# Rotary queries and keys of a retention layer: the swapped copy made by transfers inside SBUF instead of by a second projection

## The chip, the cores and the metric

The program runs on one core of one Trainium2 chip. The metric is the device time of one execution in microseconds (us). A core has TensorE (PE, matmuls into PSUM), VectorE (DVE), ScalarE (ACT), GpSimd (POOL) and SyncE (SP, which here only issues DMA transfers). The engines run on their own and meet at semaphores; each works through its own list in order, so an instruction that waits holds up all that stand behind it on that engine.

## The reference

Two layers of a model run one after the other on `x` of 8 sequences by 64 tokens by 256 channels: cross attention with a feed-forward part, retention, a mixture of two kinds of experts, and then the same three kinds of block again in other forms. The change lies in the retention of layer 0:

```python
def rot(x):                                   # 4 heads of 64 channels
    x1, x2 = jnp.split(x, 2, axis=-1)         # 32 and 32 channels
    return jnp.concatenate([x1 * cos - x2 * sin, x2 * cos + x1 * sin], axis=-1)
q1, k1 = apply_rotary(x @ Wq, x @ Wk)
attn = einsum(q, k) * D                       # D: decay by distance, causal; one chunk of 64 tokens
o = einsum(attn, v); o = rmsnorm(o, gn_weight); g = silu(x @ Wg)
return (o * g) @ Wo
```

Beside it the mixture of layer 0 needs four thresholds: the k-th smallest and k-th largest magnitude of two weight matrices of 256 by 1024 (and of their biases). These do not depend on `x`.

## The kernel before

The 512 tokens are four tiles of 128 (`t` = 0 to 3) and two halves (`h`, 256 tokens each). Activations are turned (channels on the 128 partitions) for a projection; a turned half is 128 partitions by 2 by 256. Channel 32 to 63 of a head lies on another block of 32 partitions than channel 0 to 31, so the rotation needs each block of 32 partitions of q and k beside its neighbour. The kernel before gets that neighbour from TensorE: beside `bq` and `bk` (projections with `rq_w` and `rk_w`) it computes `bqs` and `bks` with the same weights with columns swapped (`rqs_w`, `rks_w`). VectorE multiplies `bq` by the cosines (`straight`) and `bqs` by the signed sines (`swapped`), both out of PSUM, and GpSimd adds the two (`b_qk` counts these sums, four in all).

The thresholds are found bit by bit in 31 search steps that are laid between the other work. One step is a chain over three engines: VectorE compares three arrays with the candidate (L1433, three instructions behind the small `cand` L1376, `nbias` L1381 and `below` L1431) while ScalarE takes a fourth (L1018, a Sign with a running sum); TensorE counts the masks (`cnt`, L553, 48 matmuls of one column) ; VectorE copies the count out (L1447, L1449); TensorE sums over partitions (`tot`, L559); VectorE takes the next bit from it (L1370) and compares again. `search()` stands once for a `cnt` and once for a `tot` in the order of every engine.

`job_order()` lists the PSUM jobs in TensorE's order; job number i uses bank i modulo 8, so each job waits until the eighth before it has been read out. The order of each engine's work is written by hand, with the same names: `bT` turns a half, `bv` and `bg` are the value and gate projections of one tile, `bS` scores, `bO` outputs, `bOT` turned outputs, `bwo` the output projection, `cT` the start of the next block. ScalarE reads out `bv` (L1100), `bg` (L1103, a Silu, for which it loads another table and then loads the old one back, L1131) and `bO` (L1109, L1110). VectorE multiplies scores by the decay (L1654), sums squares (L1659), applies the norm and the gate (L1664, L1666). GpSimd multiplies the gates by the gain (L1984, four instructions, one per tile), behind its four sums (L1978).

Of the kernel before, what the change touches and what calls it, by code (L numbers as in the profile page):

```python
# [51 lines left out]
P = 128  # L52
# [3 lines left out]
NH = 2  # L56
# [28 lines left out]
def job_order():  # L85
# [49 lines left out]
    def scored(t):  # L135
        out.extend([("bS", t, hp) for hp in range(2)])

    def retained(t):
        out.extend([("bO", t, bp) for bp in range(2)])

    out.append(("bT", 0))
    out.extend([(n, 0) for n in ("bq", "bqs", "bk", "bks")])
# [5 lines left out]
    out.append(("bT", 1))  # L148
# [5 lines left out]
    out.append(("bq", 1))  # L154
    search()
    retained(0)
    out.append(("bqs", 1))
    search()
    retained(1)
    for n in ("bk", "bks"):  # L160
        out.append((n, 1))
        search()
    for t in range(2, 4):
        out.append(("bv", t))
        search()
    out.append(("bOT", 0))
    scored(2)
    scored(3)
    out.append(("bOT", 1))
    retained(2)  # L170
# [77 lines left out]
def _build(nc, A, out, ctx):  # L248
# [100 lines left out]
    b_wq, b_wqs, b_wk, b_wks = (part(RB, 512 * i, 2, 256) for i in range(4))  # L349
# [91 lines left out]
    def _(sp):  # L441
        def load(dst, name, src=None):
            sp.dma_start(dst, A[name] if src is None else src).then_inc(S("ld_" + name), 16)
# [21 lines left out]
        load(b_wqs, "rqs_w")  # L465
        load(b_wk, "rk_w")
        load(b_wks, "rks_w")
# [12 lines left out]
        load(d_wo, "xo_w")  # L480
        finished(sp, ("bwo", 1))
# [19 lines left out]
    def _(pe):  # L501
        parts = [0]

        def loaded(*names):
            for n in names:
                pe.wait_ge(S("ld_" + n), 16)
# [239 lines left out]
        b_w = {"bq": b_wq, "bqs": b_wqs, "bk": b_wk, "bks": b_wks}  # L746
        loaded("rq_w", "rqs_w", "rk_w", "rks_w")
# [9 lines left out]
        b_turned(1)  # L757
        for t in range(2, 4):
            retention_input("bg", t)
            search()  # L760
        retention_scores(0)
        retention_scores(1)
        fm(("bq", 1), b_wq, 0, FT, half[1])
        search()
        retention_outputs(0)
        fm(("bqs", 1), b_wqs, 0, FT, half[1])
        search()
        retention_outputs(1)
        for n in ("bk", "bks"):
            fm((n, 1), b_w[n], 0, FT, half[1])  # L770
            search()
        for t in range(2, 4):
            retention_input("bv", t)
            search()
        retention_turned(0)
        retention_scores(2)
        retention_scores(3)
        retention_turned(1)
        retention_outputs(2)
# [204 lines left out]
    def _(act):  # L984
# [143 lines left out]
        search()  # L1128
        gate(2)
        gate(3)  # L1130
        act.preload_act_table_set(TABLE)  # L1131
        search()
        outputs_b(0)
        search()
        outputs_b(1)
        search()
        root(0)
        values(2)
        root(1)
        values(3)  # L1140
        search()
        act.activation(w_size[0], w1f, ACT.Abs).then_inc(S("w_sizes"), 1)
        turned_b(0)
# [128 lines left out]
    def _(dve):  # L1272
# [346 lines left out]
        def straight(n, dst, h):  # L1619
            ps = finished(dve, (n, h)).rearrange("p (c m s) -> p c m s", c=2, s=SQ)  # L1620
            for c in range(2):
                ins = dve.tensor_tensor(dst[:, c, half[h]].rearrange("p (m s) -> p m s", s=SQ), ps[:, c],
                                        over(rot[:, 0, :], 4), ALU.mult)
            ins.then_inc(taken((n, h)), 1)

        def swapped(n, turned, h):
            ps = finished(dve, (n, h)).rearrange("p (m s) -> p m s", s=SQ)
            y = turned[:, tiles[h], :].rearrange("p t (m s) -> p (t m) s", s=SQ)
            dve.tensor_tensor(y, ps, over(rot[:, 1, :], 8), ALU.mult).then_inc(taken((n, h)), 1)
# [15 lines left out]
        swapped("bqs", Y, 0)  # L1645
        straight("bk", FK, 0)
        swapped("bks", Z, 0)
# [31 lines left out]
        for _ in range(6):  # L1679
            search()  # L1680
        decayed(0)
        decayed(1)
        search()
        straight("bq", FV, 1)
        search()
        swapped("bqs", Y, 1)
        search()
        straight("bk", FK, 1)
        squares(0)
        search()  # L1690
        swapped("bks", Z, 1)
        squares(1)
        search()
        gated(0)
        search()
        gated(1)
        decayed(2)
        decayed(3)
        squares(2)
# [229 lines left out]
    def _(pool):  # L1929
# [44 lines left out]
        for h in range(NH):  # L1974
            for b, dst, turned in (("bqs", FV, Y), ("bks", FK, Z)):
                written(pool, (b, h))
                d = dst[:, :, half[h]]
                pool.tensor_tensor(d, d, turned[:, tiles[h], :], ALU.add)\  # L1978
                    .then_inc(S("b_qk"), 1)
# [109 lines left out]
```

## Time and profile before

| | us |
|---|---|
| median of 3 runs | 636.58 (636.48 to 643.29) |
| the profiled execution | 637.22 |
| its span in the trace | 635.4 |
| busy: TensorE | 563.4 (89%) |
| busy: VectorE | 450.0 (71%) |
| busy: ScalarE | 270.7 (43%) |
| busy: GpSimd | 143.6 (23%) |

The profiled execution is 1.8 us longer than its span and 0.6 us above the median. A busy share is a mean over stages with different limits. Times in the rows are counted from the start of the span; the retention takes about 176 to 250 us.

### The profile page before, as it was taken

The numbers are of one execution on the slowest core, as the hardware profiler recorded it, in microseconds if no ns is written. First come the engines' busy times: TensorE is split into PE (matmuls) and PEld (weight loads), VectorE is DVE, ScalarE is ACT, GpSimd is POOL, SyncE is SP. The second block draws the span as 40 slices with busy tenths as digits, with TensorE's granted clock in tenths as the row PEclk, the third lists the DMA queues.
The fourth block names the chain that finished last, engine by engine and source line by source line (L and its number), as shares of the span: only waits on it lengthen the run. The fifth ranks groups of instructions, "written<-read, shape, count | busy, mean of one in ns | idle before, by whom it ended". The sixth has DMA issues, their size and how long they took to land.

```text
span 635.4 us, 12848 instructions
## 1 busy us (share of the span) xinstructions
PE 563.4 (89%) x5102; PEld 492.1 (77%) x5102; DVE 450.0 (71%) x1183; ACT 270.7 (43%) x563; POOL 143.6 (23%) x151
## 2 busy tenths in 40 slices
PE   5799999789998877899897899997899958899997
PEld 4578988668875655788686788887789958689987
DVE  3877687878574866546984678767786944998873
ACT  3345566424335744465221644452234211635351
POOL 0232322300010310000002667852000000445320
PEclk9969999769999977779999999999799977899999
DMA  8930000000020002100008100000010000232101
GB/s 291 411 126 2 2 2 2 3 1 1 2 67 1 1 2 55 31 1 3 2 0 349 49 2 0 2 2 2 0 68 2 2 3 0 68 123 77 67 1 34
DMA packets 8395, 29.43 MB, mean 46 GB/s; under 512 B 1808, under 2 KB 3472, under 8 KB 6032
## 3 DMA queue, kind: packets, MB, share of 16 engines
q1 hardware_dynamic: 8336, 28.61, 12.5%
q8 instruction: 41, 0.67, 0.4%
q14 instruction: 18, 0.15, 0.1%
HBM read 28.08 MB, written 0.52 MB: 45 GB/s over the span
## 4 chain that ended last, share of the span: by engine, by line
PE 69%; DVE 20%; ACT 5%; issue 4%; POOL 1%; DMA 0%; SPq 0%; DVEq 0%; ACTq 0%
PE psum L541 19%; PE psum L522 14%; PE psum L642 6%; PE psum L613 6%; PE psum L598 5%; DVE RC L1433 5%; PE psum L568 4%; PE psum L553 4%; PE psum L532 3%; PE psum L585 3%; DVE PR L1531 1%; PE psum L513 1%; ACT RC L1018 1%; DVE PR L1799 1%; PE psum L698 1%
## 5 line engine op out<-in xcount | busy, mean ns | idle before, releaser
L1018 ACT ACTIVATE RC<-BIG,nbias 128x2048 bf16<-128x2048 uint16 x31 | 62.0, 2001 | 41.6 <-DVE nbias L1381 37.9
L1433 DVE TENSOR_SCALAR RC<-BIG,cand 128x2048 bf16<-128x2048 uint16 x93 | 67.4, 780 | 0.0
L1939 POOL TENSOR_TENSOR KQV<-FV,hmask 128x256 f32<-128x256 f32 (+1 forms) x32 | 28.7, 919 | 141.6 <-DVE FV L1597 141.6
L553 PEld LDWEIGHTS psum<-onesb,RC 128*128 128x128 bf16 x1488 | 43.4, 97 | 20.1 <-issue 11.8
L553 PE MATMUL psum<-onesb,RC 128*128 128x1 bf16 x1488 | 45.6, 164 | 11.9 <-DVE RC L1433 10.2
L613 PE MATMUL psum<-KQV 128*128 128x256 f32 x192 | 52.8, 402 | 1.8 <-issue 1.8
L1052 ACT ACTIVATE PR<-PR,nmx 128x256 f32<-128x256 f32 x64 | 32.0, 500 | 41.6 <-DVE nmx L1536 41.5
L1912 DVE TENSOR_TENSOR BIG_r<-RC,BIG_r 128x512 fp32r<-128x512 f32 x32 | 45.0, 1456 | 5.9 <-ACT BIG_r L1267 5.9
L1950 POOL TENSOR_SCALAR BIG<-ident,rinv 128x128 f32<-128x128 f32 x64 | 37.8, 602 | 33.5 <-DVE rinv L1513 32.6
L1989 POOL TENSOR_TENSOR CTX_r<-RA,CTX_r 128x2048 fp32r<-128x2048 f32 x3 | 14.2, 4721 | 113.1 <-DVE CTX_r L1334 113.1
L613 PEld LDWEIGHTS psum<-KQV 128*128 128x128 f32 x192 | 34.2, 196 | 6.8 <-issue 3.8
L522 PE MATMUL psum<-FT,RC 128*128 128x256 f32 x128 | 32.5, 410 | 5.5 <-ACT FT L1007 3.3
L522 PE MATMUL psum<-FT,RA 128*128 128x256 f32 x112 | 30.8, 434 | 6.5 <-ACT FT L1007 6.5
L1503 DVE COPY PT<-psum 128x512 f32<-128x512 f32 x48 | 33.0, 688 | 2.4 <-PE psum L598 1.4
L1950 POOL TENSOR_SCALAR FK<-ident,rinv 128x128 f32<-128x128 f32 x32 | 20.5, 652 | 62.6 <-DVE rinv L1513 62.6
L598 PEld LDWEIGHTS psum<-BIG,PR 128*128 128x128 f32 x256 | 33.1, 192 | 1.6 <-issue 0.2
L1265 ACT ACTIVATE RC<-psum 128x512 f32<-128x512 f32 x32 | 19.0, 594 | 35.9 <-PE psum L541 34.2
L1531 DVE CUSTOM_DVE_ANT_0 PR<-psum,RB,rany 128x256 f32<-128x256 f32 x64 | 28.4, 478 | 7.2 <-PE psum L598 7.0
L522 PEld LDWEIGHTS psum<-FT,RC 128*128 128x128 f32 x128 | 25.2, 204 | 10.7 <-ACT FT L1007 3.8
L598 PE MATMUL psum<-BIG,PR 128*128 128x128 f32 x256 | 33.4, 276 | 0.0
L522 PEld LDWEIGHTS psum<-FT,RA 128*128 128x128 f32 x112 | 23.8, 219 | 11.9 <-ACT FT L1007 8.3
L522 PE MATMUL psum<-CTX,RA 128*128 128x256 f32 x128 | 32.6, 400 | 0.0
(264 smaller groups left out, 1351.7 us busy)
## 6 DMA issues: line engine op xcount, KB each, us to landing
RA<-in_fw SPq DMA_DIRECT2D x8, 1024.0 KB, 4.8
RC<-in_ffn_w SPq DMA_DIRECT2D x2, 1024.0 KB, 11.6
RA<-in_lin_w SPq DMA_DIRECT2D x2, 1024.0 KB, 17.9
CTX<-in_ctx SPq DMA_DIRECT2D x1, 1792.0 KB, 16.2
rows<-in_rows SPq DMA_DIRECT2D x1, 1738.0 KB, 7.2
RB<-in_mask SPq DMA_DIRECT2D x2, 512.0 KB, 5.6
RC<-in_eq_w SPq DMA_DIRECT2D x1, 1024.0 KB, 4.9
RC<-in_ek_w SPq DMA_DIRECT2D x1, 1024.0 KB, 7.0
```

The source lines that it names most:

```text
L522: ins = pe.matmul(ps[:, c, :], w[:, k, (c0 + c) * P:(c0 + c + 1) * P], src[:, k, tok], start=(k == 0), stop=(k == 1))
L541: ins = pe.matmul(dst, lhs(a), rhs(b), start=(first and n == 0), stop=(last and n == 2))
L553: ins = pe.matmul(ps[:, q:q + 1], smask[:, q, i * P:(i + 1) * P], onesb[:], start=(i == 0), stop=(i == 15))
L598: ins = pe.matmul(ps[:, at:at + P], PR[:, (n_s * b + s) % 4, at:at + P], inv_diag[p][:, b % 2, 2 * s + pr, :], start=True, stop=True)
L613: ins = pe.matmul(ps[:, pr * 256:(pr + 1) * 256], QD[:, i % 2, c, 2 * jj:2 * jj + 2, :], KT[:, i % 2, c, :], start=True, stop=True)
L642: ins = pe.matmul(ps[:, j, :], hid[:, k, at:at + P], w2[:, k, :], start=(k == 0), stop=(k == 2 * n_f - 1))
L1018: act.activation(smask[:, 0, :], KEY[:, 0, :], ACT.Sign, bias=nbias[:], accum_out=signs[:])\
L1433: dve.tensor_scalar(smask[:, q, :], key(q, phase), cand[:, q:q + 1], None, ALU.is_lt)\
L1503: dve.tensor_copy(PT[:, n % 4, :], ps).then_inc(taken((p + "PT", b, s)), 1)
L1531: ins = dve.tensor_tensor_reduce(PR[:, n % 4, pr * 256:(pr + 1) * 256], ps[:, pr, :], d_mask[:, i, :], rany[:, i:i + 1], -3.0e38, ALU.add, ...
L1912: dve.tensor_tensor(f_hid[e % 2][1][:, f, :], f_act[e % 2][:, f, :], f_hid[e % 2][0][:, f, :], ALU.subtract).then_inc(S("f_low"), 1)
L1950: ins = pool.tensor_scalar(inv_diag[p][:, b % 2, j, :], ident[:], rinv[:, b % 2, j:j + 1], None, ALU.mult)
```

## The change

The weights `rqs_w` and `rks_w` and the projections `bqs` and `bks` are gone. ScalarE copies `bq` and `bk` of a half out of PSUM, unrotated, into the free halves of `Y` and `Z` (`raw`). SyncE waits for each copy and issues four transfers from SBUF to SBUF, one per block of 32 partitions, which put the block at its neighbour's place in `PT` (64 KB each, 16 transfers in all). GpSimd waits for the four, multiplies them by the signed sines in place and then adds them to the cosine part. VectorE keeps `straight`, which now also waits for ScalarE's copy. In half 1 `bq` and `bk` come right behind `bT`, `bv` of tiles 2 and 3 stand where `bq` and `bqs` stood, and the search steps that lay between the projections now lie between `bO`, `bOT` and `bS`.

```diff
-    out.append(("bT", 1))
+    out.extend([("bT", 1), ("bq", 1), ("bk", 1)])
...
+        for h in range(NH):
+            for i in range(2):
+                sp.wait_ge(S("b_raw"), 2 * h + i + 1)
+                for p in range(0, P, 32):
+                    sp.dma_start(b_swap[p:p + 32, h, i, :].rearrange("p (t n) -> p t n", t=2),
+                                 b_raw[i][p ^ 32:(p ^ 32) + 32, tiles[h], :]).then_inc(S(f"b_swapped_{'qk'[i]}{h}"), 16)
...
+        def raw(n, h):
+            ps = finished(act, (n, h)).rearrange("p (t n) -> p t n", t=2)
+            act.activation(b_raw[n == "bk"][:, tiles[h], :], ps, ACT.Copy).then_inc(S("b_raw"), 1)
+
         copy_fm(("bT", 0), FT[:, :, half[0]])
+        raw("bq", 0)
         norm(1)
+        raw("bk", 0)
         norm(1)
...
         values(3)
-        search()
+        outputs_b(1)
...
         def straight(n, dst, h):
+            dve.wait_ge(S("b_raw"), 2 * h + (n == "bk") + 1)
...
-        def swapped(n, turned, h):
-            ps = finished(dve, (n, h)).rearrange("p (m s) -> p m s", s=SQ)
-            y = turned[:, tiles[h], :].rearrange("p t (m s) -> p (t m) s", s=SQ)
-            dve.tensor_tensor(y, ps, over(rot[:, 1, :], 8), ALU.mult).then_inc(taken((n, h)), 1)
...
+        straight("bq", FV, 1)
+        straight("bk", FK, 1)
+        search()
+        search()
         decayed(0)
         decayed(1)
...
-            for b, dst, turned in (("bqs", FV, Y), ("bks", FK, Z)):
+            for i, (b, dst) in enumerate((("bq", FV), ("bk", FK))):
+                n = 2 * h + i + 1
+                pool.wait_ge(S("ld_rot"), 16)
+                pool.wait_ge(S(f"b_swapped_{'qk'[i]}{h}"), 64)
+                y = b_swap[:, h, i, :].rearrange("p (m s) -> p m s", s=SQ)
+                pool.tensor_tensor(y, y, over(rot[:, 1, :], 8), ALU.mult).then_inc(S("b_rotated"), 1)
+                pool.wait_ge(S("b_rotated"), n)
                 written(pool, (b, h))
```

TensorE before, from `bT` of half 1 to the first outputs (`FT,RB` with 128x256 is a q or k projection, `RB,FT` with 128x512 a `bv` or `bg`, `onesb` a `cnt`, `cnt,onesf` a `tot`, `FV,FK` scores, `BIG,PR` outputs):

```order
L513 MATMUL psum<-ident,Z 128x128 x4
L698 MATMUL psum<-RB,FT 128x512 x2
L559 MATMUL psum<-cnt,onesf 128x8
L698 MATMUL psum<-RB,FT 128x512 x2
L553 MATMUL psum<-onesb,RC 128x1 x48
L709 MATMUL psum<-FV,FK 64x64 x16
L522 MATMUL psum<-FT,RB 128x256 x4
L559 MATMUL psum<-cnt,onesf 128x8
L724 MATMUL psum<-BIG,PR 64x128 x8
L522 MATMUL psum<-FT,RB 128x256 x4
L553 MATMUL psum<-onesb,RC 128x1 x48
L724 MATMUL psum<-BIG,PR 64x128 x8
```

The same place on TensorE in the changed kernel:

```order
L516 MATMUL psum<-ident,Z 128x128 x4
L525 MATMUL psum<-FT,RB 128x256 x8
L701 MATMUL psum<-RB,FT 128x512 x2
L562 MATMUL psum<-cnt,onesf 128x8
L701 MATMUL psum<-RB,FT 128x512 x2
L556 MATMUL psum<-onesb,RC 128x1 x48
L712 MATMUL psum<-FV,FK 64x64 x16
L701 MATMUL psum<-RB,FT 128x512 x2
L562 MATMUL psum<-cnt,onesf 128x8
L727 MATMUL psum<-BIG,PR 64x128 x8
L701 MATMUL psum<-RB,FT 128x512 x2
L556 MATMUL psum<-onesb,RC 128x1 x48
```

Both q and k projections now stand ahead of the `bg` of tile 2 and of the `tot` behind it, and `bv` fills the places behind the scores and the outputs.

GpSimd in the changed kernel, from the last product of the attention to the gains:

```order
L1986 TENSOR_TENSOR PT<-PT,rot 128x512
L1990 TENSOR_TENSOR FV<-FV,PT 128x2x256
L1986 TENSOR_TENSOR PT<-PT,rot 128x512
L1990 TENSOR_TENSOR FK<-FK,PT 128x2x256
L1986 TENSOR_TENSOR PT<-PT,rot 128x512
L1990 TENSOR_TENSOR FV<-FV,PT 128x2x256
L1986 TENSOR_TENSOR PT<-PT,rot 128x512
L1990 TENSOR_TENSOR FK<-FK,PT 128x2x256
L1996 TENSOR_TENSOR BIG<-BIG,rows 128x512 x4
```

Before, only the four sums stood there ahead of the four gains; four products have joined them.

## Rows read from the trace of the kernel before

**Rows 1.** The page: granted clock in 40 slices of the span, and the chain that ended last.

```profile
PEclk9969999769999977779999999999799977899999
...
PE 69%; DVE 20%; ACT 5%; issue 4%; POOL 1%; DMA 0%; SPq 0%; DVEq 0%; ACTq 0%
```

**Rows 2.** Chain in order of time, one search step: start us, us, what.

```profile
186.91 2.00 DVE RC L1433 x3
188.91 0.04 issue
188.96 0.55 PE psum L553 x16
189.51 1.82 PE psum L698 x4
191.34 0.14 PE psum L559 x2
191.47 0.02 issue
191.50 0.18 DVE fewer L1370
```

**Rows 3.** Timeline of PE: start us, us, engine line op [idle before <-releaser].

```profile
177.05 7.17 PE L522 MATMUL psum<-FT,RB 128*128 128x256 f32 x32 [0.69 <-ACT FT L1007]
...
198.27 0.36 PE L559 MATMUL psum<-cnt,onesf 128*128 128x8 f32 x2 [0.34 <-DVE cnt L1449]
...
205.24 1.09 PE L724 MATMUL psum<-BIG,PR 64*64 64x128 f32 x16
```

**Rows 4.** Timeline of ACT, same columns.

```profile
177.77 0.29 ACT L1000 ACTIVATE lnv<-mv,eps 128x2 f32<-128x2 f32 x1 [0.77 <-DVE mv L1290]
...
195.30 0.60 ACT L1007 ACTIVATE FT<-psum 128x512 f32<-128x512 f32 x1 [1.38 <-PE psum L513]
195.79 1.99 ACT L1018 ACTIVATE RC<-BIG,nbias 128x2048 bf16<-128x2048 uint16 x1
...
201.10 1.28 ACT L1131 ACT_TABLE_LOAD   x1
...
231.72 0.59 ACT L1109 ACTIVATE KQV<-psum 64x512 f32<-64x512 f32 x1 [1.04 <-PE psum L724]
```

**Rows 5.** Timeline of DVE, first compare of the stage and what stands ahead of it.

```profile
183.30 0.68 DVE L1629 TENSOR_TENSOR Y<-psum,rot 128x512 f32<-128x512 f32 x1
...
186.10 0.17 DVE L1370 TENSOR_TENSOR fewer<-psum,kleft 128x8 f32<-128x8 f32 x1 [0.86 <-PE psum L559]
```

**Rows 6.** Timeline of POOL in the stage.

```profile
184.07 1.26 POOL L1978 TENSOR_TENSOR FV<-FV,Y 128x512 f32<-128x512 f32 x1 [60.46 <-DVE Y L1629]
...
217.48 1.26 POOL L1978 TENSOR_TENSOR FK<-FK,Z 128x512 f32<-128x512 f32 x1 [4.66 <-DVE Z L1629]
218.71 5.84 POOL L1984 TENSOR_TENSOR BIG<-BIG,rows 128x512 f32<-128x512 f32 x4
```

**Rows 7.** Timeline of DVE: a compare with POOL idle, then one beside L1984.

```profile
206.02 2.07 DVE L1433 TENSOR_SCALAR RC<-BIG,cand 128x2048 bf16<-128x2048 uint16 x3
...
218.10 0.67 DVE L1376 SCALAR_TENSOR_TENSOR cand<-fewer,cur 128x8 f32<-128x8 f32 x1
...
218.88 1.15 DVE L1431 TENSOR_TENSOR below<-bkey,cand 128x32 f32<-128x32 uint16 x1
219.94 5.16 DVE L1433 TENSOR_SCALAR RC<-BIG,cand 128x2048 bf16<-128x2048 uint16 x3
```

**Rows 8.** Windows: stretch, PE, PEld, DVE, ACT, POOL busy (x), granted clock, DMA.

```profile
218.00:221.00 3.00, 1.57 (x4) 0.38 (x2) 2.93 (x5) 2.05 (x5) 3.00 (x3) 1.00 0.00 0
221.00:224.00 3.00, 1.06 (x32) 0.94 (x32) 3.00 (x3) 2.98 (x3) 3.00 (x3) 1.00 0.00 0
...
226.00:228.00 2.00, 1.20 (x10) 0.90 (x14) 1.97 (x5) 0.07 (x1) 0.00 (x0) 0.50 0.00 0
```

**Rows 9.** DMA issues: KB each, us to landing; then SyncE issuing four, from the timeline.

```profile
X<-in_x SPq DMA_DIRECT2D x4, 128.0 KB, 2.2
...
out_x<-X SPq DMA_DIRECT2D x4, 128.0 KB, 1.8
...
RB<-in_rqs_w SPq DMA_DIRECT2D x1, 256.0 KB, 15.2
...
0.72 1.81 SPq L446 DMA_DIRECT2D X<-in_x  x4
```

**Rows 10.** Timeline of DVE, the wait for the outputs of tile 2.

```profile
234.35 0.69 DVE L1659 TENSOR_REDUCE ms<-KQV 128x4 f32<-128x512 f32 x1 [4.83 <-ACT RA L1110]
```

More of the change, by code:

```diff
@@ L141, in job_order @@
     out.append(("bT", 0))
-    out.extend([(n, 0) for n in ("bq", "bqs", "bk", "bks")])
+    out.extend([(n, 0) for n in ("bq", "bk")])
     for t in range(2):
@@ L153, in job_order @@
     scored(1)
-    out.append(("bq", 1))
+    out.append(("bv", 2))
     search()
     retained(0)
-    out.append(("bqs", 1))
+    out.append(("bv", 3))
     search()
     retained(1)
-    for n in ("bk", "bks"):
-        out.append((n, 1))
-        search()
-    for t in range(2, 4):
-        out.append(("bv", t))
-        search()
+    search()
     out.append(("bOT", 0))
+    search()
     scored(2)
     scored(3)
+    search()
     out.append(("bOT", 1))
+    search()
     retained(2)
@@ L348, in _build @@
     a_l2 = part(RA, 5120, 8, 256)
-    b_wq, b_wqs, b_wk, b_wks = (part(RB, 512 * i, 2, 256) for i in range(4))
+    b_wq, b_wk = (part(RB, 512 * i, 2, 256) for i in range(2))
+    b_raw, b_swap = [Y, Z], PT[:].rearrange("p (h a) n -> p h a n", h=2)
     b_wv, b_wg = part(RB, 2048, 2, 512), part(RB, 3072, 2, 512)
@@ L464, in _ @@
         load(b_wq, "rq_w")
-        load(b_wqs, "rqs_w")
         load(b_wk, "rk_w")
-        load(b_wks, "rks_w")
         load(b_wv, "rv_w")
@@ L744, in b_turned @@
             written(pe, ("bT", h))
-        b_w = {"bq": b_wq, "bqs": b_wqs, "bk": b_wk, "bks": b_wks}
-        loaded("rq_w", "rqs_w", "rk_w", "rks_w")
+        b_w = {"bq": b_wq, "bk": b_wk}
+        loaded("rq_w", "rk_w")
         b_turned(0)
@@ L757, in _ @@
         b_turned(1)
+        for n in b_w:
+            fm((n, 1), b_w[n], 0, FT, half[1])
         for t in range(2, 4):
@@ L762, in _ @@
         retention_scores(1)
-        fm(("bq", 1), b_wq, 0, FT, half[1])
+        retention_input("bv", 2)
         search()
         retention_outputs(0)
-        fm(("bqs", 1), b_wqs, 0, FT, half[1])
+        retention_input("bv", 3)
         search()
         retention_outputs(1)
[L769 to L774, printed above, removed]
+        search()
         retention_turned(0)
+        search()
         retention_scores(2)
         retention_scores(3)
+        search()
         retention_turned(1)
+        search()
         retention_outputs(2)
@@ L1128, in _ @@
         search()
+        raw("bq", 1)
+        raw("bk", 1)
         gate(2)
@@ L1132, in _ @@
         search()
+        values(2)
         outputs_b(0)
         search()
+        values(3)
         outputs_b(1)
+        root(0)
+        root(1)
         search()
[L1137 to L1140, printed above, removed]
+        turned_b(0)
         search()
+        act.wait_ge(S("b_qk"), 4)
         act.activation(w_size[0], w1f, ACT.Abs).then_inc(S("w_sizes"), 1)
-        turned_b(0)
         turned_b(1)
@@ L1644, in _ @@
         normalise(1, X, Z, norms[0], "b_z")
-        swapped("bqs", Y, 0)
         straight("bk", FK, 0)
-        swapped("bks", Z, 0)
         def decayed(t):
@@ L1677, in router_norm @@
             normalise(h, Z, Y, norms[0], "c_y", "f_g", "f_b")
-        for _ in range(6):
+        for _ in range(4):
             search()
+        straight("bq", FV, 1)
+        straight("bk", FK, 1)
+        search()
+        search()
         decayed(0)
@@ L1683, in _ @@
         search()
[L1684 to L1688, printed above, removed]
         squares(0)
         search()
-        swapped("bks", Z, 1)
         squares(1)
-        search()
         gated(0)
@@ L1696, in _ @@
         gated(1)
+        search()
         decayed(2)
         decayed(3)
+        search()
+        search()
         squares(2)
@@ L1974, in _ @@
         for h in range(NH):
-            for b, dst, turned in (("bqs", FV, Y), ("bks", FK, Z)):
+            for i, (b, dst) in enumerate((("bq", FV), ("bk", FK))):
[5 more added lines that the diff above has]
+                pool.wait_ge(S("b_rotated"), n)
                 written(pool, (b, h))
                 d = dst[:, :, half[h]]
-                pool.tensor_tensor(d, d, turned[:, tiles[h], :], ALU.add)\
+                pool.tensor_tensor(d, d, b_swap[:, h, i, :].rearrange("p (t n) -> p t n", t=2), ALU.add)\
                     .then_inc(S("b_qk"), 1)
@@ L2026 @@
     a["lin2_w"] = kmajor(I["L0_xattn_lin2_w"].T)
-    swap = (np.arange(256) // 64) * 64 + (np.arange(256) % 64 + 32) % 64
     a["rq_w"], a["rk_w"] = kmajor(I["L0_attn_Wq"]), kmajor(I["L0_attn_Wk"])
-    a["rqs_w"], a["rks_w"] = kmajor(I["L0_attn_Wq"][:, swap]), kmajor(I["L0_attn_Wk"][:, swap])
     a["rv_w"], a["rg_w"], a["ro_w"] = (kmajor(I["L0_attn_W" + n]) for n in "vgo")
```

## The prediction

> **What bounds the kernel now.** I read the page first: TensorE holds 69% of the chain that ended last and VectorE 20%, at a granted clock that falls in some slices [rows 1]. A mean over the whole span says little about one stage, so I went to the chain in order of time for 176 to 250 us. There the chain changes engine every few hundred nanoseconds: it is the search that sets the pace. One step [rows 2] is a compare of 2.00 us on VectorE, the tail of the count (0.55), whatever projection TensorE has queued between `cnt` and `tot` (1.82), the `tot` (0.14), and back: from 186.72 to 191.97, about 5.3 us for one `cnt` and one `tot`. Fourteen of these calls lie between `bT` of half 0 and `cT`, before and after the change alike: a floor of 7 x 5.3 = 37 us under a stage of 74. TensorE work that fits between the calls is hidden by it; work beyond that sets the pace itself. So I must find where a removed projection was hidden and where it was not.
>
> **Removed projections.** The four of half 0 take 7.17 us, 1.79 each [rows 3], so four fewer are 7.2 us of TensorE. That is the ceiling, with 0.68 us each of VectorE (`swapped` [rows 5], 2.7 us in all). The two weight loads were issued at the start and landed 15 us later [rows 9]; TensorE first uses these weights at 177 us, so their absence is worth nothing.
>
> **Half 0, ScalarE in front of VectorE.** The first `tot` of the stage can now come at 177.05 + 2 x 1.79 + 1.82 = 182.5, 3.6 us earlier than behind four projections, but it is VectorE that will be late. `raw` of q stands ahead of a norm on ScalarE. The norm started at 177.77 when VectorE's mean was ready [rows 4]; now it waits for q, finished at 177.05 + 1.79 = 178.85, and for the copy of 0.60 (as the one at 195.30, same shape [rows 4]): 179.5, so 1.7 us later, and VectorE waits for it. Both `swapped` (1.4 us) stood ahead of the first compare, so VectorE reaches the next bit at 186.1 (its start before [rows 5]) + 1.7 - 1.4 - 0.9 (its wait for TensorE there, gone) = 185.5. The gain at the first compare is about 0.5 us, where TensorE alone would have allowed 3.6.
>
> **The transfers.** No transfer inside SBUF is in the trace. The nearest rows are loads and stores of 128 KB, which land 1.8 to 2.2 us after issue; four issues take 1.81 us [rows 9]. The last of four thus lands 1.4 + 2.0 = 3.4 us after the copy. The bounds are 1.4 + 1.8 and, if such a transfer behaved like the weight loads in a full queue, 1.4 + 15. I take 3.4, as the queue is empty here. On SyncE only the mask loads stand behind them, needed 70 us later. The scores of half 0 start at about 205, and q and k of half 0 are ready near 189, so even 15 us more would hardly be seen. The transfers themselves cost nothing; what they trigger does.
>
> **GpSimd.** Four products are added; the sum of the same shape takes 1.26 and a gain, which also reads a broadcast, 5.84 / 4 = 1.46 [rows 6]. I take 1.26, 5.0 us in all. They are hidden from TensorE but not from VectorE. With GpSimd idle three compare instructions take 2.07; beside the four gains they take 5.16, `below` takes 1.15 and `cand` 0.67 [rows 7]: each instruction waits about 1.0 us for one of GpSimd's, 4.5 us for the step. (By the Trainium skill, "SBUF — State Buffer", section "Who interferes with whom", VectorE and GpSimd share one pair of ports, locked for a whole instruction, and an instruction with operands in PSUM and one in SBUF stays out of it. The trace agrees with a wait of 1.0 to 1.1 us a time, and the `swapped` at 183 to 185 was not slowed. By that rule a compare could lose up to one whole GpSimd instruction, 1.26, for each of its own, which would make my sum about 1 us longer.)
>
> In half 0 the four GpSimd instructions run from 182.9 (179.5 + 3.4) one behind the other, each second one waiting for `straight`, and slowed by the two norm instructions of VectorE: until about 189. The first compare starts at 185.7 and so ends near 191.2 instead of 188.9: **+2.3**, against -0.5 if nothing collides. I call this shift d. Everything behind it up to `bT` of half 1 follows (194.8 + d).
>
> **Half 1.** Let X = 197.75 + d be the end of `bq` (FT copied at 195.9 [rows 4] + 1.8). `bk` ends at X+1.8, `bg` of tile 2 at X+3.6, and only then comes the `tot`: X+3.75, where it stood at 198.3 before [rows 3], 3.2 + d earlier. This is the price of bringing the projections forward. The signs of this step stand on ScalarE behind both gates and the table load of 1.28 [rows 4], at X+9.6; the compare without collision ends at X+6.6 and is hidden by them. But q lands at X + 0.6 + 3.4 = X+4.0, exactly as VectorE starts the compare at X+4.1, and q product, q sum, k product, k sum and four gains now form one backlog of eight instructions, some 11 us. The compare pays four or five waits and ends near X+10.7, the count X+11.3: **+1.5** beyond the signs. Then scores (0.7) and `bv` (1.8): `tot` at X+14.0, next compare X+14.1 to X+16.7, with the last gains beside it to X+18.2: **+1.5**. Outputs of tile 0 1.09 [rows 3], `bv`, count, outputs of tile 1 and its reading on ScalarE with the signs ahead: X+22.3. From there VectorE does squares, norm and gate of tile 0 before it may take the `tot`: compare X+24.4 to 27.0, decay, compare X+29.4 to 32.0, count X+32.6, outputs of tiles 2 and 3: ScalarE starts to read them at X+34.5 (a weight magnitude of 1.9 us ahead of it). Before, this reading starts at 231.72 [rows 4] and everything behind it has the same order in both kernels.
>
> With d = 2.3 that is 234.5, **+2.8 us**. With no collision (d = -0.5, and 1.5 + 1.5 gone, and 1.1 for work that then no longer queues behind the late counts) it is 197.25 + 30.4 = 227.7, **-4.0**. What was gained is one slow compare of 4.5 us and the 4.8 us that VectorE stood idle before the outputs of tile 2 [rows 10], which now hold two compares. What is paid is the later `tot`, the three collisions and 4.4 us of idle TensorE at X+20.
>
> Whether the second compare in half 1 pays is the least certain of the three. I take half of the 1.5: **+2 us**. On the profiled execution 637.2 + 2 = 639.2; that lies 0.6 above the median shown, so **638.6**. Own range of this case: 635 to 641.
>
> **Rivals.**
> *No collision* (chance 0.27). The transfers land a microsecond or two earlier or later and GpSimd works while VectorE waits, as its sum at 184.07 nearly did. For it: that sum cost VectorE nothing that its rows show. Against: eight instructions in a row are longer than any pause of VectorE here. It gives -4; if the slow clock of 226 to 230 [rows 8] goes as well, -3 more: 629.6 to 634, likeliest 632.7.
>
> *The clock falls under the projections* (0.20, the slower side). Ahead of 226 TensorE was busy 1.57 of 3 and 1.06 of 3 us, and from then on was granted 0.50 [rows 8], that is 1.2 instead of 2.4 GHz. In half 1 the same kind of pause now comes at X+6 to X+11, and what follows is no longer light work but two `bv`, twice as long at 1.2 GHz (+1.8 each), with the counts and outputs, and a second pause at X+20. It decides from the point at which the first compare of half 1 collides fully. +2.8 + 3.6 = +6.4, and less or more for the outputs: 641 to 646.
>
> *The transfers are slow or the sums late* (0.05). It would take more than 12 us for the scores to wait; then each microsecond counts once. 640 to 650.
>
> *The collision case* has the rest, 0.48.
>
> **The numbers.** About 1% (6.4 us) is what a measurement of this kernel can tell from no change. Faster by more than that needs no collision and the clock too: 0.09. Slower needs the clock case in its upper half, or slow transfers: 0.17. Within: 0.74. The range takes in the no-collision sum and most of the clock case: 630.5 to 644.5.
>
> **What would show it.** Right: `Y L1302` of VectorE starts near 180.0; the first compare of the stage ends behind 190.5; in half 1 the `tot` behind `bT` comes 5 us later than before, and three compare instructions beside GpSimd's products take 4 us or more; VectorE is no longer idle for 4.8 us ahead of the outputs of tile 2. Wrong: compares of 2.07 throughout (then the first rival), or granted clock 0.50 while a `bv` runs (the second). Reading of tile 2's outputs more than 4 us ahead of 231.7 [rows 4] would mean that TensorE, not the search, set the pace.

## The result and the profile after

| | before | after |
|---|---|---|
| median of 20 runs, us | 636.53 | 643.29 |
| lowest to highest | 632.09 to 643.29 | 635.73 to 646.33 |
| the profiled execution | 637.22 | 641.70 |
| its span | 635.4 | 639.9 |
| the stage: first `bq` projection to first `cT` projection | 177.05 to 251.87, 74.8 | 174.91 to 256.59, 81.7 |

The ratio of after to before is 1.0091 (95% interval 1.0065 to 1.0117): 5.8 us slower. That is a little under the 1% that the prediction took as the least difference to be told; the interval leaves no doubt that there is a loss. Executions of one kernel differ by about 11 us, and the mean granted clock of an execution goes with its time (after: 635.73 us at 0.929, most of the others 641 to 645 at 0.914 to 0.917), so the ratio leaves out those more than 1.5% above the fastest. The stage itself is 6.9 us longer. It began 2.1 us earlier, by code that the change doesn't touch, so the span grew by 4.5. The start of the stage lies anywhere from 173 to 179 us in the profiles of this study. I therefore count from the start of the first projection, E: 177.05 before, 174.91 after.

The page of the kernel after: granted clock in 40 slices, and the chain that ended last (they answer to [rows 1]). Slices 12 to 16 cover 176 to 256 us.

```profile
PEclk9979999779979757889999999999799977899999
...
PE 68%; DVE 20%; ACT 5%; issue 4%; DMA 2%; SPq 1%; POOL 1%; DVEq 0%; ACTq 0%
```

The clock digits of those slices were 9, 9, 9, 7, 7 and are 7, 9, 7, 5, 7. In one window from 172 to 250 us the granted clock is 0.91 before and 0.76 after:

```profile
172.00:250.00 78.00, 64.60 (x669) 48.60 (x668) 53.80 (x156) 39.84 (x65) 10.86 (x8) 0.91 0.05 15
```

```profile
172.00:250.00 78.00, 58.66 (x589) 42.03 (x588) 49.78 (x141) 41.42 (x68) 15.95 (x12) 0.76 0.10 28
```

(Columns as in [rows 8].) TensorE has 80 instructions fewer in this window: the change removed 32, and the others come later. It is also slower at part of those that it kept. Timeline of TensorE after (columns as in [rows 3]):

```profile
174.91 3.72 PE L525 MATMUL psum<-FT,RB 128*128 128x256 f32 x16 [0.69 <-ACT FT L1010]
...
180.32 1.96 PE L701 MATMUL psum<-RB,FT 128*128 128x512 f32 x4
187.67 1.82 PE L556 MATMUL psum<-onesb,RC 128*128 128x1 bf16 x48 [5.39 <-DVE RC L1445]
189.35 3.76 PE L701 MATMUL psum<-RB,FT 128*128 128x512 f32 x4
...
193.19 2.81 PE L701 MATMUL psum<-RB,FT 128*128 128x512 f32 x4
...
197.05 0.63 PE L516 MATMUL psum<-ident,Z 128*128 128x128 f32 x4
...
203.64 0.28 PE L562 MATMUL psum<-cnt,onesf 128*128 128x8 f32 x2
...
210.34 3.78 PE L701 MATMUL psum<-RB,FT 128*128 128x512 f32 x4
...
225.16 1.09 PE L736 MATMUL psum<-ident,RA 128*128 128x128 f32 x4 [4.18 <-DVE RA L1672]
...
236.84 4.91 PE L535 MATMUL psum<-RB,RA 128*128 128x256 f32 x16
...
248.18 6.05 PE L535 MATMUL psum<-RB,RA 128*128 128x256 f32 x16 [0.73 <-issue]
```

The idle time of 5.39 us at 182.28 is the first thing to see; no such pause was there before, where the two projections that are now gone took 3.6 us of this time and the first count came 2.1 us earlier. Behind it `bv` of tile 1 takes 3.76 us and `bg` 2.81 instead of 1.8 to 1.96. Windows of the same kernel around this pause:

```profile
182.00:184.00 2.00, 0.28 (x1) 0.00 (x0) 2.00 (x4) 1.95 (x4) 1.92 (x2) 1.00 0.38 93
184.00:185.00 1.00, 0.00 (x0) 0.00 (x0) 1.00 (x4) 0.65 (x2) 1.00 (x2) 0.84 0.00 0
185.00:186.00 1.00, 0.00 (x0) 0.00 (x0) 0.93 (x5) 0.40 (x1) 0.92 (x2) 0.50 0.00 0
...
190.00:192.00 2.00, 2.00 (x3) 0.67 (x2) 0.00 (x0) 0.00 (x0) 0.00 (x0) 0.50 0.00 0
...
195.00:196.00 1.00, 1.00 (x10) 0.43 (x9) 1.00 (x3) 0.00 (x0) 0.00 (x0) 1.00 0.00 0
```

TensorE was busy 0.28 us of the 2 ahead of 184; the mean clock of the next microsecond is 0.84, and from 185 it is 0.50 (1.2 GHz). It is still 0.50 from 190 to 192, where TensorE is busy all the time, and is back at 1.00 (2.4 GHz) only from 195. The pause lasts 5.4 us and the slow clock some ten.

The last line of TensorE shown is the output projection of half 1: 6.05 us, behind a pause of 3.99. The kernel before has the same (timeline of TensorE before):

```profile
241.53 1.09 PE L733 MATMUL psum<-ident,RA 128*128 128x128 f32 x4 [3.70 <-DVE RA L1666]
243.35 6.16 PE L532 MATMUL psum<-RB,RA 128*128 128x256 f32 x16 [0.73 <-issue]
```

So this slow stretch is no part of what the change costs.

VectorE after, the stretches that answer to [rows 5], [rows 7] and [rows 10]:

```profile
177.99 0.48 DVE L1314 SCALAR_TENSOR_TENSOR Y<-Y,mv,rows 128x256 f32<-128x256 f32 x1 [2.40 <-ACT rstd L1004]
...
182.31 2.04 DVE L1311 TENSOR_SCALAR Z<-X,mv,rstd 128x256 f32<-128x256 f32 x2
...
185.12 0.38 DVE L1388 SCALAR_TENSOR_TENSOR cand<-fewer,cur 128x8 f32<-128x8 f32 x1
...
185.60 1.26 DVE L1443 TENSOR_TENSOR below<-bkey,cand 128x32 f32<-128x32 uint16 x1
186.78 2.07 DVE L1445 TENSOR_SCALAR RC<-BIG,cand 128x2048 bf16<-128x2048 uint16 x3
...
204.54 4.10 DVE L1445 TENSOR_SCALAR RC<-BIG,cand 128x2048 bf16<-128x2048 uint16 x3
208.56 1.24 DVE L1408 TENSOR_SCALAR cur<-cand 128x8 f32<-128x8 f32 x1
...
214.73 1.29 DVE L1393 SCALAR_TENSOR_TENSOR nbias<-fewer,nnext 128x1 f32<-128x1 f32 x1
...
237.86 0.69 DVE L1665 TENSOR_REDUCE ms<-KQV 128x4 f32<-128x512 f32 x1 [4.36 <-ACT RA L1119]
```

And GpSimd and SyncE after ([rows 6, 9] before), each in its own fence:

```profile
181.59 1.27 POOL L1986 TENSOR_TENSOR PT<-PT,rot 128x512 f32<-128x512 f32 x1 [59.35 <-DMA PT<-Y]
...
204.97 1.45 POOL L1986 TENSOR_TENSOR PT<-PT,rot 128x512 f32<-128x512 f32 x1 [18.15 <-DMA PT<-Y]
...
211.07 4.93 POOL L1996 TENSOR_TENSOR BIG<-BIG,rows 128x512 f32<-128x512 f32 x4
```

```profile
177.56 2.49 SPq L482 DMA_DIRECT2D PT<-Y  x4
```

ScalarE after, its three rows answering to [rows 4]:

```profile
176.94 0.60 ACT L1100 ACTIVATE Y<-psum 128x512 f32<-128x512 f32 x1 [2.08 <-PE psum L525]
...
209.60 0.19 ACT L1021 ACTIVATION_READ_ACCUMULATOR RC<-BIG,nbias 128x1 f32 x1
...
235.24 0.59 ACT L1118 ACTIVATE KQV<-psum 64x512 f32<-64x512 f32 x1 [0.38 <-PE psum L727]
```

### The profile page after: what moved, and what is told of

It reads as the page before. It is cut to its first block, busy times and chain, and to the rows that moved or that the text cites. A ratio compares the mean times of both kernels' runs of the same rounds, so it can differ in the third digit from the quotient of the medians.

```text
span 639.9 us, 12813 instructions
## 1 busy us (share of the span) xinstructions
PE 561.3 (88%) x5070; PEld 488.8 (76%) x5070; DVE 450.0 (70%) x1179; ACT 273.2 (43%) x567; POOL 148.0 (23%) x155
## 3 DMA queue, kind: packets, MB, share of 16 engines
q1 hardware_dynamic: 8816, 29.14, 12.8%
## 4 chain that ended last, share of the span: by engine, by line
PE 68%; DVE 20%; ACT 5%; issue 4%; DMA 2%; SPq 1%; POOL 1%; DVEq 0%; ACTq 0%
PE psum L544 19%; PE psum L525 12%; PE psum L616 6%; PE psum L645 6%; PE psum L601 5%; DVE RC L1445 5%; PE psum L556 4%; PE psum L571 4%; PE psum L535 3%; PE psum L588 3%; DMA RA<-in_q_w 2%; PE psum L701 2%; DVE PR L1543 1%; DVE PR L1805 1%; SPq L442 1%
## 5 line engine op out<-in xcount | busy, mean ns | idle before, releaser
L1945 POOL TENSOR_TENSOR KQV<-FV,hmask 128x256 f32<-128x256 f32 (+1 forms) x32 | 28.7, 919 | 154.2 <-DVE FV L1609 129.5
L525 PE MATMUL psum<-FT,RA 128*128 128x256 f32 x112 | 28.9, 414 | 6.4 <-ACT FT L1010 6.4
L525 PEld LDWEIGHTS psum<-FT,RC 128*128 128x128 f32 x128 | 25.1, 203 | 10.7 <-ACT FT L1010 3.8
L544 PE MATMUL psum<-RB_r,BIG_r 128*128 128x256 f32 x160 | 27.9, 307 | 4.5 <-DVE BIG_r L1838 4.5
```

What stands on the lines that cost most here:

```text
L525: ins = pe.matmul(ps[:, c, :], w[:, k, (c0 + c) * P:(c0 + c + 1) * P], src[:, k, tok], start=(k == 0), stop=(k == 1))
L544: ins = pe.matmul(dst, lhs(a), rhs(b), start=(first and n == 0), stop=(last and n == 2))
```

## The experiments

Each ratio is to the kernel before on the same chip, with its 95% interval. "Stage" is that of the profiled execution, as in the table above: 74.8 before, 81.7 after. In the first set (`x1` to `x4`) the kernel before ran at a median of 639.0 us, in the others at 636.8 and 637.1, so the ratios of that set may read up to 0.3% low; their medians are given beside them. A stage is read from one execution, a ratio from 4 to 12 of the variant; where they disagree, the text says so.

**x1_order: the new order with the four projections of before.** Kernel before, with

```diff
-    out.append(("bT", 1))
+    out.extend([("bT", 1), ("bq", 1), ("bqs", 1), ("bk", 1), ("bks", 1)])
...
-    out.append(("bq", 1))
+    out.append(("bv", 2))
```

> The kernel before with the new order alone: bqs and bks stay, and all four projections of half 1 stand right behind bT; no transfers, no products on GpSimd. If the order of the changed kernel is what costs (the tot behind bT comes after four projections and a bg, 7.2 + 1.8 us, then the chain of outputs, squares and gate ahead of a compare), this is slower than before by about as much as the change or more: ratio 1.006 to 1.012. If the cost lies in what the transfers bring (ScalarE's copies ahead of the norms, GpSimd beside the compares, TensorE with nothing to do), it is 0.996 to 1.003. By the theory of the clock it keeps 1.00 from 186 to 200, as TensorE is never idle there.

Ratio 1.0029 (0.9988 to 1.0069), median 641.6, stage 84.3. The profile and the time don't agree: the profile shows a stage 9.5 us longer, the time a loss of 2 us that can't be told from none. Part of the 9.5 is a slow clock right at the start of half 1 (timeline of TensorE; these 31 matmuls take 8.64 us, where 32 of the same kind take 7.17 in [rows 3]):

```profile
193.58 8.64 PE L520 MATMUL psum<-FT,RB 128*128 128x256 f32 x31 [0.69 <-ACT FT L1005]
```

The expectation of 1.00 from 186 to 200 missed: the granted clock was 0.50 from 194 to 196, although TensorE had stood idle for no longer than 0.69 us ahead of it. The same fall came in `x6` below, where a projection at 192.03 took 3.44 us, in an order that is that of before up to there, and not in the profile of before, where it took 1.99. So a long pause isn't the only thing that the clock falls behind, and this fall came in some profiles and not in others. What the order costs by itself is left open by this run.

**x2_transfers: the transfers with the old order.** Kernel after, with `job_order()` and the lists of the engines as before, less the swapped projections.

```diff
-    out.extend([("bT", 1), ("bq", 1), ("bk", 1)])
+    out.append(("bT", 1))
...
-    out.append(("bv", 2))
+    out.append(("bq", 1))
```

> The changed kernel with the old order: q and k of half 1, bv and the search calls stand where they stood before, the swapped projections are simply gone. If transfers and GpSimd's products are the cost, in half 0 the same as in the changed kernel: about +2 us at the first compare and +2 for bv and bg at a slow clock at 190 to 195, and the slow compare beside the gains stays; ratio 1.004 to 1.010. If the new order is the cost: 0.992 to 1.002.

Ratio 1.0083 (1.0046 to 1.012), median 643.4, stage 81.6: all that the whole change costs, as the first of the two expectations had it. The pause is 5.37 and `bv` behind it 3.76, as after. The profiled execution was the slowest of its twelve (646.25 us), but up to `bT` of half 1 it loses the same 4.6 us as after. The loss comes with the transfers and the missing projections also in the old order.

**x3_fill0: part of the pause filled.** Kernel after, with `bg` of tile 0 computed three times into the same bank (the same values; 3.6 us of TensorE more):

```diff
-            for k in range(2):
+            for k in times * [0, 1]:
...
-            retention_input("bg", t)
+            retention_input("bg", t, 3 if t == 0 else 1)
```

> The changed kernel with the gate projection of tile 0 computed three times into the same bank (3.6 us of TensorE work more, the same result), inside the pause of 5.4 us ahead of the first count. Theory of the clock: the pause is cut to under 2 us, the granted clock stays 1.00 from 182 to 200, bv of tile 1 takes 1.8 to 2.0 us instead of 3.8 and bg of tile 1 1.9 instead of 2.8, and the kernel gets 2 to 3 us faster than the changed kernel by more work: ratio to before 1.004 to 1.006. Rival, that the loss comes from waits and collisions alone: the same time as the changed kernel, 1.009, or slower.

Ratio 1.0024 (0.9983 to 1.0065), median 641.8, stage 81.6. The expectation of a clock of 1.00 and a shorter stage missed; the time lies below both ratios that I had expected, for which the profile shows no reason. The pause shrank to 1.96 us, and still the clock fell, only later, and was back at the same time. Timeline and windows of `x3_fill0`:

```profile
187.68 1.82 PE L556 MATMUL psum<-onesb,RC 128*128 128x1 bf16 x48 [1.96 <-DVE RC L1445]
189.36 3.76 PE L701 MATMUL psum<-RB,FT 128*128 128x512 f32 x4
```

```profile
186.00:188.00 2.00, 0.33 (x13) 0.36 (x14) 2.00 (x3) 2.00 (x2) 0.81 (x1) 1.00 0.00 0
...
190.00:194.00 4.00, 4.00 (x7) 1.77 (x6) 0.55 (x5) 0.60 (x1) 0.00 (x0) 0.50 0.00 0
...
195.00:196.00 1.00, 1.00 (x11) 0.43 (x10) 1.00 (x3) 0.00 (x0) 0.00 (x0) 1.00 0.00 0
```

TensorE is busy 0.33 us of 186 to 188, the end of the pause and the start of the count; by 188 the clock is down, where after it was down at 185. This pause, filled in part, didn't save the clock.

**x4_gains: two gains earlier.** Kernel after, with the gains of tiles 0 and 1 ahead of the products of half 1 on GpSimd:

```diff
+            if h:
+                gains(0)
...
-        for t in range(NT):
+        gains(2)
```

> The changed kernel with GpSimd's gains of tiles 0 and 1 ahead of the products of half 1, in its idle time before them, so that the backlog in half 1 is six instructions, not eight. Theory of collisions: the compare at 214 pays no wait (1.2 us less) and the one at 204 the same: ratio 1.006 to 1.008. Theory of the clock: the compares of half 1 are mostly hidden by the signs or by bv, so it changes less than 1 us, 1.008 to 1.010.

Ratio 1.0019 (0.998 to 1.0057), median 640.6, stage 80.2. The compare beside the products still takes 4.10 us, but the wait in front of the next one is gone (`nbias` 0.15 instead of 1.29). The ratio lies below both that I had expected. The profiled execution was the slowest of the twelve (647.1 us), so I read from it the lengths of single instructions, not its stage.

**after_again: the kernel after once more,** beside `x5` to `x7`, with no edit.

> The changed kernel once more, unchanged, on the same chip as the next three, to have a ratio of the same hour: 1.007 to 1.010 by every theory.

Ratio 1.0085 (1.0043 to 1.0127), stage 81.7. The result holds.

**x5_fill: the three long pauses filled.** Kernel after, with `bg` of tile 0 computed four times, and four matmuls of a projection into the bank of each of two turned outputs ahead of their own values, which overwrite them:

```diff
+        BUSY = {0: 2, 3: 2}
...
+            for k in BUSY.get(t, 0) * [0, 1]:
+                pe.matmul(ps, FT[:, k, 0:P], b_wv[:, k, :], start=(k == 0), stop=(k == 1))
...
-            retention_input("bg", t)
+            retention_input("bg", t, 4 if t == 0 else 1)
```

> The changed kernel with work that only keeps TensorE busy: the gate projection of tile 0 four times (its pause of 5.4 us closed to under 0.5), and two projections of 1.8 us into the bank of the turned outputs ahead of the transposes of tile 0 and of tile 3 (pauses of 4.2 and 4.0 us). 12.7 us of TensorE more, the same result. Theory of the clock: no 0.50 between 186 and 195, nor behind 222; bv 1.9 instead of 3.8, outputs of tiles 2 and 3 2.1 instead of 3.7, the output projections 3.7 instead of 4.9 and 6.0; the retention gets 6 to 8 us shorter than in the changed kernel; ratio 0.998 to 1.002. Rival, that waits and collisions alone make the loss: 1.008 to 1.012.

Ratio 0.9961 (0.9923 to 0.9999), stage 74.9 (in the fastest of its twelve executions, 632.24 us; the median is 634.40). TensorE does some 12.7 us of useless work more and the kernel is 1.2% faster than after (0.9961 / 1.0085), more than I had expected. Timeline of TensorE, then two windows, of `x5_fill`:

```profile
178.76 7.11 PE L701 MATMUL psum<-RB,FT 128*128 128x512 f32 x16
186.13 1.79 PE L556 MATMUL psum<-onesb,RC 128*128 128x1 bf16 x48 [0.25 <-DVE RC L1449]
187.78 1.96 PE L701 MATMUL psum<-RB,FT 128*128 128x512 f32 x4
...
242.22 3.69 PE L535 MATMUL psum<-RB,RA 128*128 128x256 f32 x16 [0.73 <-issue]
```

```profile
188.00:190.00 2.00, 2.00 (x7) 1.03 (x7) 0.33 (x3) 0.71 (x3) 0.00 (x0) 1.00 0.00 0
...
222.00:224.00 2.00, 1.89 (x75) 1.71 (x75) 1.97 (x7) 1.52 (x3) 0.00 (x0) 1.00 0.00 0
226.00:230.00 4.00, 3.05 (x62) 2.90 (x64) 2.48 (x9) 4.00 (x4) 0.00 (x0) 0.52 0.02 4
```

`bv` takes 1.96 again and the clock is 1.00 where half 0 had its pause and from 220 to 226. It still falls elsewhere: 0.50 from 207 to 209 and from 217 to 219, 0.52 from 226 to 230. With that last one the outputs of tiles 2 and 3 took 3.68 us, where I had expected 2.1. The collisions of half 0 are still there (the norms 2.06, `below` 1.26), so this experiment shows what the clock does there: with the pause filled, `bT` of half 1 starts 2.5 us earlier. It does not show that the clock is all of the loss. These are starts on TensorE, counted from E, from the timelines of one execution each:

| from E, us | before | after | `x5` | `x11` (below) |
|---|---|---|---|---|
| first count | 10.7 | 12.8 | 12.8 | 10.7 |
| `bT` of half 1 | 17.6 | 22.1 | 19.7 | 17.6 |
| outputs of tiles 2 and 3 | 52.9 | 58.3 | 55.3 | 53.1 |
| output projection of half 1 | 66.3 | 73.3 | 68.9 | 67.2 |
| `cT`, the end of the stage | 74.8 | 81.7 | 74.9 | 75.2 |

Up to the output projection of half 1 the filling gives back 4.4 of the 7.0 us that the change had lost there, and 2.6 stay, 2.1 of them lost at the first count already. The last 2.4 of the 6.8 come from that projection, 3.69 instead of 6.05, and the kernel before has the same slow one. That `x5` ends level with before is thus a coincidence of two sums.

**x6_before_fill: the same filling in the kernel before** (`bv` of tile 3 twice, and four matmuls ahead of the last turned output).

```diff
+        BUSY = {3: 2}
...
-            retention_input("bv", t)
+            retention_input("bv", t, 2 if t == 3 else 1)
```

> The kernel before with the same kind of filling: bv of tile 3 twice (into the pause ahead of the slow compare) and two projections ahead of the transposes of tile 3. Theory of the clock: the output projection of half 1 takes 3.7 instead of 6.2 us and the 0.50 of 226 to 231 goes or shrinks: 2 to 4 us faster, 0.994 to 0.998. Rival: no change or slower by the added work, 1.000 to 1.004.

Ratio 0.9889 (0.9834 to 0.9944), stage 73.2. The output projection of half 1 takes 3.69 instead of 6.16, as expected: before, too, had a pause behind which the clock was low, so filling is worth something there as well. The stage gives back 1.6 us and the time 7; the stage of the profiled execution started 3.9 us earlier than that of before, for which nothing in the edit is a reason. I take the sign from this run and not the size.

**x7_before_gains: before with all four gains ahead of the sums of half 1.**

```diff
+            if h:
+                pool.wait_ge(S("ld_rows"), 16)
+                for t in range(NT):
+                    written(pool, ("bg", t))
...
+                    pool.tensor_tensor(g4, g4, over(row("gn"), 4), ALU.mult).then_inc(S("b_gain"), 1)
```

> The kernel before with GpSimd's four gains ahead of the two sums of half 1, where it is idle, instead of behind them. Theory of collisions: the compare of 7.0 us (from cand to the last mask) takes 2.6, TensorE waits less for it and the clock has no reason to fall at 225: 4 to 6 us faster in the retention, ratio 0.991 to 0.995. Rival, that this compare is hidden by the signs and the projections: 0.998 to 1.001.

Ratio 0.9914 (0.987 to 0.9958), stage 71.6. The slow compare of [rows 7] is gone (timeline of VectorE):

```profile
218.64 0.67 DVE L1376 SCALAR_TENSOR_TENSOR cand<-fewer,cur 128x8 f32<-128x8 f32 x1
...
219.53 2.07 DVE L1433 TENSOR_SCALAR RC<-BIG,cand 128x2048 bf16<-128x2048 uint16 x3
```

`cand` still waits for the sum on GpSimd, 0.67; the compare takes 2.07 instead of 5.16. The stage got 3.2 us shorter, not the 4 to 6 that I had expected. The changed kernel has no compare of 5 us beside its gains either, by its order: that was one of the credits in the sum of the prediction.

**x8_before_both: before with the gains early and the filling ahead of the last turned output.** The edits of `x7`, and `BUSY = {3: 2}` of `x6`.

> The kernel before with both that helped it: GpSimd's four gains ahead of the sums of half 1, and two projections of filling ahead of the transposes of tile 3. If the two gains are of different stretches (the slow compare at 218 to 226, the pause at 238 to 242) they add: the retention in 69 us instead of 71.6, ratio 0.985 to 0.990. If the second was chance: as the gains alone, 0.991.

Ratio 0.9893 (0.9821 to 0.9965), stage 68.8, the shortest of the study. Window of `x8_before_both`:

```profile
172.00:250.00 78.00, 70.04 (x723) 52.08 (x723) 56.05 (x168) 42.93 (x70) 10.53 (x8) 0.98 0.12 31
```

The clock is 0.98 over this window. By its ratio this version beats both kernels; beside `x7` alone the time doesn't tell them apart.

**x9_after_best: after with all three remedies** (`x5`, the gains of `x4`, and the norm ahead of the copy, as in `x10`).

```diff
-        raw("bq", 0)
         norm(1)
+        raw("bq", 0)
...
+                gains(0)
```

> The changed kernel at its best: the filling of x5, gains of tiles 0 and 1 ahead of half 1's products, and the norm ahead of the copy of q on ScalarE. If the changed kernel only lacked busy TensorE and free ports it comes near the filled kernel before: retention 73 to 74 us, ratio 0.990 to 0.995. If its order is worse in itself, it stays at 0.996.

Ratio 0.9936 (0.9901 to 0.9971), stage 72.0. Better than before, with a stage still 3.2 longer than that of `x8`, its counterpart without the change; by time the two can't be told apart. Nothing here shows the change to be worth anything once its pauses are filled.

**x10_norm_first: after with the norm ahead of the copy of `bq`.**

```diff
-        raw("bq", 0)
         norm(1)
+        raw("bq", 0)
```

> The changed kernel with the norm ahead of the copy of q in half 0 on ScalarE. By the prediction's step the copy costs VectorE 1.7 us there, so the retention gets 1 to 1.7 us shorter, ratio 1.006 to 1.008. By the theory of the clock the first compare is then beside GpSimd's products instead of the norm, and the pause of TensorE stays over 4 us: the clock falls all the same and less than 1 us is won, 1.008.

Ratio 1.0058 (1.0022 to 1.0094), stage 80.9. VectorE's norm is no longer late, and the first compare starts at 184.57, E+9.3 instead of E+11.9, to run into GpSimd in its turn (timelines of VectorE and TensorE of `x10_norm_first`):

```profile
184.57 4.14 DVE L1445 TENSOR_SCALAR RC<-BIG,cand 128x2048 bf16<-128x2048 uint16 x3
```

```profile
186.52 0.54 PE L556 MATMUL psum<-onesb,RC 128*128 128x1 bf16 x16 [3.83 <-DVE RC L1445]
...
189.22 3.76 PE L701 MATMUL psum<-RB,FT 128*128 128x512 f32 x4
```

The compare takes 4.14 instead of 2.07 and ends at E+13.4 where it ended at E+13.9: one collision is exchanged for another. The pause is still 3.83 (I had expected over 4) and `bv` behind it 3.76, so the clock still falls.

**x11_half1: half 0 as before, half 1 as changed** (the four projections of before in half 0, transfers in half 1 alone).

```diff
-    out.extend([(n, 0) for n in ("bq", "bk")])
+    out.extend([(n, 0) for n in ("bq", "bqs", "bk", "bks")])
...
-        for h in range(NH):
+        for h in (1,):
```

> Half 0 as before (four projections, no copies, no transfers), half 1 as changed (transfers, new order). Theory of the clock: 1.00 stays up to 208, so what half 0 lost goes, 4.6 us up to bT of half 1 of which 2.3 by the clock; what half 1 lost stays: retention 77 us instead of 81.7, ratio 1.002 to 1.005. If half 1 were the whole cost: 1.008.

Ratio 0.997 (0.9938 to 1.0003), stage 75.2. Timeline of TensorE of `x11_half1`:

```profile
188.63 1.96 PE L703 MATMUL psum<-RB,FT 128*128 128x512 f32 x4
...
206.79 3.52 PE L703 MATMUL psum<-RB,FT 128*128 128x512 f32 x4
...
221.29 1.09 PE L738 MATMUL psum<-ident,RA 128*128 128x128 f32 x4 [3.93 <-DVE RA L1681]
```

With half 0 as before there is no pause at 182 and `bv` is 1.96. In half 1 the changed part has its slow `bv` (3.52) and its pause (3.93), and yet the stage is only 0.4 longer than before. I had expected 2.2. So the change in half 1 alone costs nothing that these numbers can tell, and the change in half 0 on top of it costs 81.7 - 75.2 = 6.5 us of stage, 1.0091 / 0.997 = 1.2% of time. By the table under `x5`, 4.6 of the 6.5 are there when `bT` of half 1 starts: 2.1 by the later first count, 2.5 by the low clock behind it. The other 1.9 arise in half 1, where the code of the two kernels is the same: the scores of half 0 take 0.85 us in `x11` instead of 1.19, the outputs of tile 0 1.09 instead of 1.62, the two output projections 4.12 and 5.64 instead of 4.91 and 6.05. Why the clock was low for a shorter time there is open.

## Why the prediction came out as it did

The step that failed is the sentence that put the clock among the rivals and left it out of the likeliest sum: "+2 us" there, "+6.4, 641 to 646" for **the clock falls under the projections**. The second came: +6.9 in the stage, 643.29 us. That is outside the 635 to 641 of the likeliest case, 4.7 above its 638.6, and in the middle of this rival, which had 0.20 against 0.48. The whole range, 630.5 to 644.5, and the 0.74 for a change within 1% held, but only because they took in most of this rival; the sum itself had missed the cost. The prediction's own sign against its likeliest case, 0.50 while a `bv` runs, came twice, at 189.35 and at 210.34.

That this rival named so nearly the right number is in part luck. It had the clock fall in half 1 only, under two `bv` of +1.8 each. One of them was slow (3.78 at 210.34), the other was not (1.98 at 215.82); the second slow `bv` stood in half 0. I had looked for the pause in half 1 only. The larger one is in half 0, and my own steps held it: a `tot` possible at 182.5 and a first compare that ends near 191.2. Between them stand one `bg` and nothing else; I had worked out both ends and never written down what TensorE does in between, or what [rows 8] would then say of it.

Step by step, by E (lengths in us):

- *ScalarE in front of VectorE*: forecast 1.7 us; the norm on VectorE starts 3.08 us behind E instead of 1.28. Right.
- *Transfers*: they land 2.0 us after issue, as assumed, but four issues take 2.49, not 1.81. GpSimd starts 4.05 us behind the end of the copy (177.54), where 3.4 stood: a term a little too small.
- *GpSimd and d*: forecast +2.3 at the end of the first compare. It ends at 188.85, E+13.9, before at E+11.85: +2.1. The waits fell on the small instructions and not on the compare: the norms 2.04 (0.73 in `x10`), `below` 1.26 instead of 0.19, `cand` 0.38, the compare itself 2.07. Right in sum, by another place.
- *`bT` of half 1*: forecast "follows" with d. It came 4.6 us later instead of 2.3: 2.1 by d, and 2.5 because `bv` took 1.8 more and `bg` 0.85 more at the lower clock. This is the failed step in the rows: a term for the clock in half 0, put at nothing, measured 2.5 (the same 2.5 that `x5` gives back).
- *The `tot` behind `bT`*: forecast 5.5 later (3.2 + d), measured 28.7 against 21.2, 7.5 later; the 3.2 was 2.9.
- *The compare beside the products*: 4.10 and `cur` 1.24, as forecast in kind, but its +1.5 was not paid: ScalarE's signs end at 209.79, and the count's copy stands at 209.93. Hidden; the sum was too high here. TensorE had no idle stretch of 5 us beside it, as the rival had it, only 0.90 and 1.12 between the parts of the count, and still `bv` behind it took 3.78 at 0.50.
- *The next one*: `nbias` 1.29, the compare 2.07. +1.1, between the 0.75 taken and the 1.5.
- *The pause at X+20*: forecast 4.4, measured 4.18, and the clock falls in it too: the outputs of tiles 2 and 3 behind it take 3.67 instead of 2.58, `bwo` of half 0 4.91 instead of 3.72. (The scores took 1.19 in both kernels: before was at 0.50 there too, by [rows 8].)
- *Idle VectorE ahead of the outputs of tile 2*: forecast gone, measured 4.36 (before 4.83). Wrong: the compares did move ahead of it, and the outputs came later by as much.
- *Reading of tile 2's outputs*: 235.24, E+60.3, before E+54.7: +5.7, where +2.8 stood without the clock (+2 as taken) and +6.4 with it. Behind it the prediction had counted nothing more; `bwo` of half 0 adds the 1.2 that make 6.9.

The *no collision* rival is out: the collisions are there in half 0. *Slow transfers* is out: 2.0 us each. What the runs show beyond the argument is where the loss arises. Taking half 0's part away (`x11`) gives back 6.5 us of stage, 4.6 of them by `bT` of half 1. Filling the pause there (`x5`) gives back 2.5 of these 4.6 with transfers and collisions in place, so this part is the clock's; the other 2.1 are the late first count, which the prediction had right. That the other 6.8 - 2.5 us of `x5` also answer to filled pauses is shown as a sum, not pause by pause, as three were filled at once, and 2.4 of it belong to a slow projection that before has too. `x3` lost the clock with 1.96 us of idle time left. (The Trainium skill, "TensorE: Matmul & The Clock Gate", section "What's actually happening", has it that the throttled state is the default and activity releases it; `x5`, where useless matmuls speed up the useful ones, agrees.)

Open remain the cost of the new order alone (`x1`), what made the clock fall where no long pause stood ahead of it (`x1`, `x6`, and `x5` at 216), and why the times of `x6` and `x7` gained more than their stages: their profiled executions entered the stage 3.9 and 2.3 us earlier, in code that no edit touched.

## What to carry to other kernels

Before removing work from an engine with a clock that follows its activity, write down what the engine does in the time set free: if the next work on it hangs on a slower chain, the removed matmuls may have been what kept the rest at full speed. Four projections of 1.8 us were removed and 6.9 us were lost. Look first for a wait to remove: here moving four GpSimd instructions out of the way of one compare gained 0.9% (`x7`, 3.2 us of stage) where the change lost as much. And before an experiment is called the proof, compare it with its counterpart on the other kernel, milestone by milestone: a sum that comes out level can be made of other parts. Judge a term of a sum together with the clock that its neighbours will run at.

## What the runs showed of the hardware

- Behind a pause of TensorE of 5.4 us the granted clock was 0.50 for some ten microseconds, part of them (190 to 192) with TensorE busy all the time. It also fell in or behind pauses of 3.83 (`x10`), 4.18 and 3.99 us (after), and behind one of 1.96 (`x3`) that a count followed.
- It fell without such a pause too: to 0.50 from 194 in `x1`, with no idle time over 0.69 us ahead, and at 216 in `x5`, with none over 0.78.
- Some 12.7 us of repeated matmuls made a kernel of 643 us 1.2% faster.
- A transfer of 64 KB inside SBUF landed 2.0 us after issue, and four issues took 2.49 us of SyncE, where four of 128 KB from memory took 1.81 [rows 9].
- Instructions of VectorE of 128x8 and 128x1 elements lasted 1.24 and 1.29 us beside GpSimd: the wait is for one of its instructions, not a share of its own length. The second ended at 216.02, and GpSimd's gains at 211.07 + 4.93 = 216.00. (The Trainium skill, "SBUF — State Buffer", section "Who interferes with whom", has it that whoever comes second is fully blocked, and counts `tensor_scalar` and instructions with two inputs in SBUF among those that can be; both of these rows agree.)
